# Attention with a pipelined feed-forward: one second-layer piece of chunk 1 handed on to chunk 2, and the slot tables of chunks 1 to 3 set anew

### Which function is being tuned?

```python
q, k = rope(rmsnorm(q, q_scale)), rope(rmsnorm(k, k_scale))
attn = softmax((q * 8 ** -0.5) @ k.T)          # per head, 1024 x 1024
x = layernorm(x + (attn @ v) @ w_proj + b_proj)
h = silu(x @ w1.T * w1_s) * (x @ w2.T * w2_s)   # 128 -> 512, twice
h = gelu(h @ h1.T * h1_s)                       # first hidden layer, 512 -> 512
h = gelu(h @ h2.T * h2_s)                       # second hidden layer, 512 -> 512
x = layernorm(x + h @ w3.T * w3_s)              # 512 -> 128
```

### What was edited?

Chunk 1 does three of its four second-layer pieces itself (before: all four) and leaves the fourth to slot 4, in step 1, of chunk 2; chunk 2 goes on leaving its fourth to slot 4 of chunk 3. The tables of all three chunks are set anew: where a table has no entry for a chunk, that of the chunk before holds.

```diff
-UP_SLOTS = {1: (22, 25, 28, 31, 34, 37, 40, 44), 2: (22, 25, 28, 31, 34, 37, 41, 44)}
-GATE_STEPS = {1: (8, 11, 12, 15), 2: (8, 10, 12, 15)}
-GATE_SLOTS = {1: (28, 41, 44, 49), 2: (31, 39, 41, 46), 3: (33, 39, 45, 47)}
-HIDDEN_SLOTS = {1: ((50, 52), (57, 57), (60, 60), (63, 63)), 2: ((50, 50), (56, 56), (60, 60), (61, 61)), 3: ((50, 52), (56, 56), (60, 60), (61, 61))}
-SPLIT_SLOTS = {1: (64, 64, 64, 65), 2: (62, 63, 64, 64), 3: (64, 64, 64, 64)}
-SECOND_SLOTS = {1: ((65, 65), (69, 69), (76, 76), (85, 86)), 2: ((65, 65), (68, 68), (77, 77), (81, 81)), 3: ((65, 65), (67, 67), (78, 80), (88, 91))}
-SECOND_SPLIT_SLOTS = {1: (67, 83, 83, 85), 2: (67, 70, 72, 80), 3: (66, 66, 67, 70)}
+UP_SLOTS = {1: (22, 25, 28, 31, 34, 37, 40, 44), 3: (22, 25, 28, 31, 34, 37, 41, 44)}
+GATE_STEPS = {1: (8, 10, 12, 15), 2: (9, 11, 12, 15), 3: (8, 10, 12, 15)}
+GATE_SLOTS = {1: (31, 43, 43, 45), 2: (37, 41, 44, 45), 3: (33, 37, 44, 49)}
+HIDDEN_SLOTS = {1: ((50, 52), (55, 55), (58, 58), (63, 63)), 2: ((50, 50), (56, 56), (60, 60), (62, 62)), 3: ((51, 51), (56, 56), (60, 60), (61, 61))}
+SPLIT_SLOTS = {1: (65, 66, 66, 66), 2: (64, 64, 64, 65), 3: (65, 65, 65, 65)}
+SECOND_SLOTS = {1: ((66, 66), (69, 69), (77, 77), (86, 86)), 2: ((65, 65), (68, 68), (76, 76), (69, 70)), 3: ((65, 65), (68, 75), (90, 90), (93, 93))}
+SECOND_SPLIT_SLOTS = {1: (71, 80, 80, 81), 2: (66, 68, 69, 83), 3: (67, 67, 68, 75)}
 SESSION_STEP = {1: 20}
-CARRIED_SLOTS = {3: ((4, 4),)}
-PROJ_SLOT = {1: 7, 3: 8}
+CARRIED_SLOTS = {2: ((4, 4),)}
+PROJ_SLOT = {1: 7, 2: 8}
 X_SLOT = {1: 16}
-DOWN_SLOT = {2: 86}
-Y_SLOT = {2: 91}
-HELD_STEPS = {1: (2, 14, 18, 19, 20, 22, 23, 25, 28), 2: (2, 14, 18, 19, 20, 22, 25, 28, 30), 3: (2, 14, 18, 19, 20, 22, 28)}
+DOWN_SLOT = {2: 86, 3: 85}
+Y_SLOT = {2: 93, 3: 91}
+HELD_STEPS = {1: (2, 14, 18, 19, 20, 22, 23, 25), 2: (2, 14, 18, 19, 20, 22, 25, 28, 30)}
...
 def second_pieces(c):
-    return (HM, HM - 1, REST_FROM)[c - 1]
+    return (HM - 1, HM - 1, REST_FROM)[c - 1]
```

### What does the profiler show before the change?

How to read it: one execution, slowest core, us unless ns; L and a number is a source line. 1 busy time by engine, 2 the same in 40 slices (tenths; PEclk the granted TensorE clock), 3 DMA queues, 4 the chain that set the end, 5 groups by cost and what they waited for, 6 DMA issues and landing times.

```text
span 349.9 us, 5700 instructions
## 1 busy us (share of the span) xinstructions
PE 330.7 (95%) x2093; PEld 135.6 (39%) x2093; DVE 214.9 (61%) x449; ACT 302.9 (87%) x360; POOL 29.9 (9%) x48
## 2 busy tenths in 40 slices
PE   8999999999899999998999999999999999999993
PEld 3432223222332354432332444434323543356782
DVE  2998988768437736312558447345477366187865
ACT  3799999899999988889999899998999899978241
POOL 5022211103010000000100000012000000020002
PEclk9999999999999999999999999999999999999998
DMA  6918936334503030021130300304030200010002
GB/s 201 342 68 310 291 141 215 134 107 173 176 2 107 4 107 0 22 87 56 53 89 19 107 3 2 107 1 139 0 109 25 83 0 3 0 31 2 0 2 63
DMA packets 14847, 29.56 MB, mean 84 GB/s; under 512 B 2704, under 2 KB 7200, under 8 KB 14816
## 3 DMA queue, kind: packets, MB, share of 16 engines
q1 hardware_dynamic: 11104, 17.02, 16.3%
q0 software_dynamic: 3280, 11.82, 9.4%
q10 hardware_dynamic: 432, 0.33, 0.3%
HBM read 17.65 MB, written 9.44 MB: 77 GB/s over the span
## 4 chain that ended last, share of the span: by engine, by line
issue 46%; PE 34%; ACT 8%; DVE 7%; DMA 3%; POOL 1%; ACTq 0%; POOLq 0%; DVEq 0%
PE ps L609 10%; ACT probs L1059 7%; PE ps L595 5%; PE ps L814 4%; PE ps L655 4%; PE ps L559 2%; DMA mean<-in_means 1%; PE ps L646 1%; PE ps L882 1%; PE ps L773 1%; DMA out_y<-rope 1%; POOL rs L528 1%; DVE ffn L1328 1%; PE ps L571 1%; DVE rope L1296 1%
## 5 line engine op out<-in xcount | busy, mean ns | idle before, releaser
L1059 ACT ACTIVATE probs<-ps 128x1024 f32<-128x1024 f32 x256 | 242.7, 1039 | 17.7 <-PE ps L595 16.3
L609 PE MATMUL ps<-probs,va 128*9 128x512 f32 x896 | 112.4, 594 | 3.1 <-ACT probs L1059 2.5
L595 PE MATMUL ps<-qa,ka 32*128 32x512 f32 x512 | 73.8, 494 | 2.7 <-ACT probs L1059 1.9
L595 PEld LDWEIGHTS ps<-qa,ka 32*128 32x128 f32 x512 | 30.3, 181 | 95.0 <-ACT probs L1059 53.0
L655 PE MATMUL ps<-g_hi,w_hi 128*128 128x512 f32 x88 | 37.3, 424 | 2.3 <-DVE ffn L1328 1.8
L1328 DVE TENSOR_SCALAR ffn<-ps,col 128x512 f32<-128x512 f32 x24 | 18.0, 750 | 31.8 <-PE ps L655 22.1
L655 PE MATMUL ps<-g_lo,w_hi 128*128 128x512 f32 x88 | 34.6, 393 | 0.0
L609 PEld LDWEIGHTS ps<-probs,va 128*9 128x9 f32 x896 | 15.8, 89 | 47.8 <-issue 26.2
L528 POOL TENSOR_TENSOR rs<-ve,mhalf 128x4 f32<-128x4 f32 x5 | 5.1, 1019 | 215.1 <-DVE ve L1291 215.1
L655 PEld LDWEIGHTS ps<-g_hi,w_hi 128*128 128x128 f32 x88 | 16.5, 187 | 16.3 <-issue 7.0
L1265 DVE STREAM_TRANSPOSE o_tok<-ps 128x512 f32<-128x512 f32 x15 | 10.7, 714 | 15.6 <-PE ps L609 15.6
(11 more groups left out here) (181 smaller groups left out, 370.8 us busy)
## 6 DMA issues: line engine op xcount, KB each, us to landing
ka<-k_scr SPq DMA_DIRECT2D x56, 128.0 KB, 2.7
k_scr<-parts POOLq DMA_DIRECT2D x8, 512.0 KB, 4.0
q_scr<-parts POOLq DMA_DIRECT2D x8, 512.0 KB, 4.4
qa<-q_scr SPq DMA_DIRECT2D x56, 64.0 KB, 2.3
va<-v_all SPq DMA_DIRECT2D x14, 144.0 KB, 2.1
ffn<-in_h POOLq DMA_DIRECT2D x1, 1024.0 KB, 9.1
h_raw<-in_h POOLq DMA_DIRECT2D x1, 1024.0 KB, 8.7
xT<-in_x_t SPq DMA_DIRECT2D x3, 256.0 KB, 6.2
```

Source lines behind the costliest of these rows:

```text
L595: mm = pe.matmul(s_tile(u)[:, i, :], ka[rows, slot, kt * P:(kt + 1) * P], qa[rows, slot, :], start=True, stop=not shifted)
L609: mm = pe.matmul(ps[32 * h:32 * h + VW, O_BANK, :], v, probs[:, step % 4, h, :], start=(kt == 0), stop=(kt == KT - 1))
L1059: nc.scalar.activation(probs[:, step % 4, 2 * pair:2 * pair + 2, :], s_tile(u), ACT.Exp).then_inc(exp_done, 1)
```

### What were the times without the change?

| what | before |
| --- | --- |
| median of 3 runs | 351.08 us (351.02 to 351.33) |
| the profiled execution: time, span | 351.63 us, 349.9 us |
| PE (TensorE) busy | 330.7 us, 95% of the span |
| ACT (ScalarE) busy | 302.9 us, 87% |
| DVE (VectorE) busy | 214.9 us, 61% |
| 256 exponentials (L1059) | 242.7 us, 1039 ns each |
| L655, 128x512 products of the hidden layers, high part | 88 matmuls, 424 ns each |

### What did the forecast say?

TensorE was taken to set the pace late in each chunk, ScalarE early. From 351.08 us, less 0.65 (chunk 1), plus 1.3 (chunk 2), less 0.9 (tables), it predicted 350.8 us, range 349.2 to 352.1 us.

### Faster or slower?

Run time stayed within half a per cent, up by 0.28%.

The changed kernel takes 351.95 us (median of 16 runs) against 351.20 us before (16 runs); the ratio is 1.0028, with a 95% interval of 1.0015 to 1.0041. The forecast had the sign wrong: it said 350.8 us. The profiled execution of the changed kernel took 353.75 us (span 352.0). Two of the other 15 runs, 354.49 and 354.72 us, have the same mean clock of 0.986; the rest have 0.995 to 0.999.

What follows compares the result with a forecast made beforehand.

Steps and rivals of the forecast that it cites:

- The removal in chunk 1 gives 0.65 us: Late chunk 1: taking out the 2.05 us piece saves at most ScalarE's two gaps just behind it, 0.65 us.
- the fast rival: Chunk 1 behind the GELU session: TensorE's freed time shortens the whole stretch, end near 349.5 us; no chance of its own.
- The piece costs chunk 2 the same 1.3 us: Early chunk 2, between logits of steps 1 and 2: ScalarE waits 1.3 us, as at chunk 3's same slot.
- The new tables give back 0.9 us: Chunks 1 to 3: re-spread first- and second-layer pieces save 0.9 us of ScalarE waits, the least certain term.
- The strongest way to a slower end: Moved slots shift waits, the 0.9 us fails, chunk 2 keeps its stall: 351.8 us; slower by over 0.2% had chance 0.31.

### Why was the prediction wrong?

**The main cause of the measured outcome is that the moved piece puts a new wait of 1.32 us into chunk 2, while chunk 1 gives back only 0.65 us, and that the new tables win back none of the difference.** The piece is one second-layer piece of eight matmuls. It now stands early in chunk 2, between the logits of two of the 32 attention steps, where ScalarE needs the next logits for its exponentials. With it moved and every other table left as it was, the stretch from the start of chunk 1 to the GELU session of chunk 2 (the place in a chunk where ScalarE leaves the exponentials for GELU) is 0.68 us longer than before, and the whole is 0.57 us longer by the stretches between ScalarE's table loads; with the new tables on top it is 0.72 us longer, and 0.75 us by the times.

- *The removal in chunk 1 gives 0.65 us, the sum of the two waits behind the piece.* This held: with the move alone these two waits vanished, the waits ahead of them stayed, and the rest of the 2 us that TensorE was freed of turned into two new waits of 0.41 us for ScalarE. So the fast rival, 349.5 us by a shorter stretch behind the session, did not happen either.
- *The piece costs chunk 2 the same 1.3 us that it costs chunk 3.* This held: 1.32 us in the changed kernel, 1.33 us with the move alone. The piece and a product with the values lie between the logits of steps 1 and 2, 3.43 us from start to start. ScalarE has then done all the logits that it had.
- *The new tables give back 0.9 us in chunks 1 to 3.* This is the step that failed. The changed kernel is at +0.72 us by its trace, the move alone at +0.57, so on top of the move the tables cost 0.15 us where a gain of 0.9 us was expected of them. The estimate counted the waits that a new slot would remove, and not where they would come up again. The 0.15 us is the rest of gains and losses, and so small that two traces can hardly tell it from nothing: the stretch behind the last exponential, with the same tables in four kernels, is 41.48 to 41.60 us long in their traces. Up to the session of chunk 2 the tables gained 0.12 us: the 1.24 us wait behind the session of chunk 1 shrank to 1.01 us, but an extra wait of 0.53 us came ahead of it. With the old first-layer slots of chunk 1 put back, the 0.64 us that the front won came back behind the session as 0.81 us, and the kernel stayed at 352.08 us. Between the sessions of chunks 2 and 3 they lost 0.24 us, most of it in the three waits just ahead of the session of chunk 3, which came to 1.67 us instead of 1.48. In chunk 3 they gained 0.67 us ahead of the last exponential and lost 0.70 us behind it. There the values put off at step 30 delay what TensorE does after the attention: with that put-off alone undone the end returned from 41.60 to 41.02 us, and the kernel was 0.40 us over before and not 0.75.
- *The strongest way to a slower end, the tables shift waits instead of removing them, 351.8 us.* This is what happened, at 351.95 us; without the 0.9 us the forecast's own terms give 351.73 us. It was named with the right mechanism, but a slower end was given a chance of 0.31 and a faster one 0.42. That its time came so close is in part luck: the tables did not do nothing, they gained 0.79 us and lost 0.94 us.

How much of the loss is the move's depends on the order in which the two halves are put in. The new tables with the piece left in chunk 1 took 352.45 us, 1.13 us over before, and on top of them the move was a gain of 0.38 us. In that kernel the piece stands behind a product with the values that is no longer put off at step 28, and ScalarE waits 1.77 us for it. So the loss of about 0.6 us by the move is shown beside the old tables, where the prediction had priced it, and not beside the new ones.

Both sizes of the move were read from single waits, one of them next to a twin of the same piece, and came out within 0.05 us. The size that decided the sign had no row of its own. What stays open is whether the carried piece would cost less elsewhere: the one try, in halves at slots 4 and 7, ran into the attention projection's use of the same PSUM bank, took 1.1 us longer than the changed kernel, and says nothing about other slots.

The busy shares would not have told any of this: TensorE is at 95% and VectorE at 61% in both pages, ScalarE at 87 and 86%. For judging how close a kernel is to its roofline, the Trainium skill ("Perfetto Trace Analysis", its opening) calls matmul busy time a bad metric, as matmuls are pipelined; no run here tests that use.

### What carries over to other kernels?

Work that moves from a stretch where one engine is late to one where another is late must be paid twice in the sum: count what the old place really gives (here 0.65 us of a 2.05 us piece) and look for a twin of the new place in the trace (here 1.31 us). Don't credit a new schedule with every wait it removes: here 0.64 us won ahead of the session came back as 0.81 us behind it. So compare whole stretches between fixed marks, such as table loads, on either side. Look for work that is put off at the end of a phase in the phase behind it; here it cost about 0.6 us there.

### What did the runs show that was not expected?

In two of the eight profiled executions, those of the changed kernel and of the move alone, TensorE's granted clock fell by half at the start of chunk 1. The windows of the profiled changed kernel (busy us of each engine with instruction counts, then the granted clock, the DMA share and GB/s):

```profile
core 0: us, PE busy (x) PEld busy (x) DVE busy (x) ACT busy (x) POOL busy (x), PEclk, DMA share, GB/s
...
86.00:88.00 2.00, 1.02 (x12) 0.34 (x12) 0.00 (x0) 1.98 (x3) 0.00 (x0) 1.00 1.00 379
88.00:90.00 2.00, 1.78 (x12) 0.39 (x4) 1.21 (x3) 1.99 (x3) 0.00 (x0) 0.86 0.20 74
90.00:92.00 2.00, 1.80 (x10) 0.12 (x8) 0.77 (x2) 2.00 (x3) 0.00 (x0) 0.50 0.75 242
92.00:94.00 2.00, 2.00 (x13) 1.52 (x10) 0.00 (x0) 1.12 (x3) 0.00 (x0) 0.50 0.54 175
94.00:96.00 2.00, 2.00 (x12) 0.97 (x15) 1.00 (x3) 1.21 (x2) 0.00 (x0) 0.50 0.01 2
96.00:98.00 2.00, 2.00 (x20) 0.39 (x12) 1.11 (x9) 1.55 (x2) 0.73 (x1) 0.94 0.00 0
```

The same windows of the kernel before stay at full clock, though TensorE was about as busy there ahead of it (1.05 us of 2, against 1.02):

```profile
86.00:88.00 2.00, 1.05 (x8) 0.12 (x8) 0.42 (x3) 1.98 (x4) 0.00 (x0) 1.00 0.93 354
...
90.00:92.00 2.00, 1.37 (x12) 0.30 (x10) 1.67 (x4) 2.00 (x4) 0.00 (x0) 1.00 0.58 170
```

A clock of 0.50 is 1.2 GHz in place of 2.4. It held for some 7 us and came some 2 us after a lull in which TensorE stood 0.98 us, waiting for ScalarE; the kernel before has the same wait of 0.98 us there. ScalarE waited 0.88, 0.79 and 0.68 us in the time of the low clock, where the kernel before has no wait. The Trainium skill ("TensorE: Matmul & The Clock Gate", "What's actually happening") names these two levels, and says that the window of the monitor runs free and is not reset when a kernel starts. The 0.50 in two profiles and 1.00 in six at the same instructions agree with that. But chance may not be all of it: mean clocks of 0.992 and below were listed in 12 of 71 runs of the changed kernel and the six kernels of the experiments, and in none of the 42 runs of the kernel before beside the experiments, although the instructions up to there are the same. One of the 16 earlier runs of the kernel before took 352.91 us, and its clock is not on record. The reason was not looked for.
